# Reordering the prologue of a one-core AdaLN + LoRA-FFN kernel: table split, chunk sums, late copies and two stores

## The chip, the cores and the metric

The kernel runs on one core of one Trainium2 chip. The metric is device microseconds (us) of one execution. Before the change the median of three runs is 183.14 us (182.26 to 183.59). The engines are called PE (TensorE, matmuls; PEld is its weight load), DVE (VectorE), ACT (ScalarE), POOL (GpSimd) and SP (SyncE, which only issues DMAs here). Each runs its own instruction list in order; they meet at semaphores.

## The reference, cut to what matters

`x` is 128 samples of 32 channels by 512 values. A small network on `cond_128` gives each sample 8 softmax weights, and from them its own 32x32 channel mix and 32 biases. The mixed rows go through a base projection, a rank-16 LoRA with 8 experts whose weights are a sparsemax, and the result is added to `x`.

```
h   = gelu(gelu(cond @ W0 + b0) @ W1 + b1)
att = softmax(h @ W2 + b2)                      # 128 x 8
agg_w, agg_b = sum_k att[:, k] * (weight[k], bias_k[k])
y   = agg_w @ x + agg_b                         # per sample, 32 x 512
w   = sparsemax(y @ W_router.T + b_router)      # 8 experts
out = x + y @ W_base.T + b_base + sum_e w_e * (y @ lora_A[e]) @ lora_B[e]
```

## The kernel before, in words

The 4096 rows of `x` are 32 tiles of 128 rows (4 samples each); tile t lies in `xs[:, t]` and is stored from there. `proj` holds base projection, LoRA A and router as four chunks of 128 input features by 648 columns (`proj_raw[:, c]`, `raw(c)`). Precision is kept by splitting operands into a high and a low part (`proj_hi`/`proj_lo`, `y_hi`/`y_lo`, `lb_hi`/`lb_lo`, `gT_hi`/`gT_lo`) and multiplying three of the four pairs.

**Loads.** SP issues all loads from one queue in this order: `cond`, chunk 0 of `proj`, `wk` (the table of the 8 mixing matrices, 96x512), chunk 1, constants, chunks 2 and 3, tiles 1 and 2, `lora_b`, tile 0, the base bias, tiles 3 to 5 (L228 to L241).

**Prologue.** PE warms up on zeros (L579), does the two layers and the logits (L581 to L587) with single `first_tile(c, h)` pieces in between; these multiply the raw first tile, unmixed, with half h of chunk c (two hardware matmuls a piece) and add up in PSUM to `v0`. DVE casts chunk 0 (L430), adds the logits' bias and takes the maximum (L433, L435), splits the table into terms (`wk_signed` L438, `wk_terms` L440), then normalizes the softmax (L443 to L450) that ACT has exponentiated (L369). PE transposes `att` (L593), DVE copies it (`attT`, L453), PE multiplies it with the table (`aggregate`, L597). DVE and ACT lay the result out as block-diagonal mixing matrices for the first 8 tiles (`mixm`, L460 and L355, 8 copies each); the rest is kept in `agg_late` (L392, L531) and laid out later by `late_mix` (L206).

**Column sums.** POOL adds the four chunks one after the other (`proj_sum`, L281, L285, and L289 in two halves); PE multiplies the sum with ones (L611), DVE copies the small part (`csum_small`, L473). Only then does POOL make the router bias (`router_bias`, L296 and L300) and behind it the low parts of chunks 2 and 3 (`lo_proj`, L276); chunk 1's it makes ahead of that, chunk 0's is DVE's (L426).

**Main loop.** In turn t PE waits for `y_lo` of tile t, runs 24 `project` matmul pairs (L630; chunk c waits in turn 1 for its high and low parts), a transposition of g and the LoRA output of an earlier tile in between (L641), and mixes tile t+2 (L615). DVE does the routing of tile t (`route`, L494 to L510), the low part of tile t+2 (L477) and the output sum (`finish`, L517); ACT the high part (L320), the transposition of g by DMA (L340 to L349) and a scaled row (L329); POOL adds that row and the base bias to `xs` (L269, L272). `lb_lo` (L534) stands in DVE's turn 1 ahead of its `late_mix` copies, which ACT and DVE make two each in turns 2 to 5; PE waits for them all before it mixes tile 8, in turn 6 (L682).

**End.** The last tile is stored in a middle part (SP) and two outer parts (both ACT, L417 and L418), the last but one in two halves (SP L250, ACT L420).

Of the kernel before, what the change touches and what calls it, by code (L numbers as in the profile page):

```python
# [8 lines left out]
ALU = mybir.AluOpType  # L9
# [4 lines left out]
P = 128  # L14
# [5 lines left out]
def adaln_ffn_program(nc: bass.Bass, x, cond, wk, proj, b_row, lora_b, consts, out):  # L20
# [32 lines left out]
    with ctx:  # L53
# [10 lines left out]
        y_lo = sb("y_lo", [P, 2, C, P], F32R)  # L64
        proj_raw = sb("proj_raw", [P, C, 2 * HALF + P])
        proj_sum = sb("proj_sum", [P, 2, HALF])
        v0 = sb("v0", [P, 2, HALF])
        proj_hi = sb("proj_hi", [P, C, 2, HALF], F32R)
        proj_lo = sb("proj_lo", [P, C, 2, HALF], F32R)
# [116 lines left out]
        proj_hi_done = [sem(f"proj_hi_done{c}") for c in range(C)]  # L186
        csum_mm, wk_split, warm_r_set = sem("csum_mm"), sem("wk_split"), sem("warm_r_set")
        csum_small_done, csum_base_done = sem("csum_small_done"), sem("csum_base_done")
        proj_added, proj_sum_done = sem("proj_added"), sem("proj_sum_done")
        v0_mm, v0_done = sem("v0_mm"), sem("v0_done")  # L190
        proj_lo_done = [sem(f"proj_lo_done{c}") for c in range(C)]
        lb_hi_done, lb_lo_done = sem("lb_hi_done"), sem("lb_lo_done")
# [21 lines left out]
        @block.sync  # L214
        def _(sp):
            def load(t):
                sp.dma_start(xs[:, t, :], x_t[t]).then_inc(x_in[t], 16)

            def store(t):
                sp.wait_ge(out_done, t + 1)  # L220
                sp.dma_start(out_t[t], xs[:, t, :]).then_inc(stored, 16)

            w = proj.shape[1] // C

            def load_proj(c):
                sp.dma_start(proj_raw[:, c, :], proj[:, c * w:(c + 1) * w]).then_inc(proj_in[c], 16)

            sp.dma_start(cond_sb[:, :], cond).then_inc(cond_in, 16)  # L228
            load_proj(0)
            sp.dma_start(wk_raw[:, :], wk).then_inc(wk_in, 16)  # L230
            load_proj(1)
            sp.dma_start(const_sb[:, :], consts).then_inc(const_in, 16)
            load_proj(2)
            load_proj(3)
            load(1)
            load(2)
            sp.dma_start(lb_raw[:, :], lora_b).then_inc(lb_in, 16)
            load(0)
            sp.dma_start(b_base[:, :], b_row.broadcast_to([P, D])).then_inc(b_row_in, 16)
            for t in range(3, AHEAD):  # L240
                load(t)  # L241
            for t in range(LAST - 1):
                if t + AHEAD < TILES:
                    load(t + AHEAD)
                store(t)
            xs_last = xs[:, LAST:TILES + 1, :].rearrange("p t d -> p (t d)")
            sp.wait_ge(mid_done, 1)
            sp.dma_start(mid(out_t[LAST]), mid(xs_last)).then_inc(stored, 16)
            sp.wait_ge(half_done, 1)
            sp.dma_start(out_t[LAST - 1][:, 0:BH], xs[:, LAST - 1, 0:BH]).then_inc(stored, 16)  # L250
            sp.wait_ge(stored, 16 * (TILES + 3))

        @block.gpsimd
        def _(pool):
# [24 lines left out]
            pool.wait_ge(proj_in[0], 16)  # L279
            pool.wait_ge(proj_in[1], 16)  # L280
            nc.gpsimd.tensor_tensor(proj_sum[:, :, :], raw(0), raw(1), ALU.add).then_inc(proj_added, 1)  # L281
            for c in range(2, C - 1):
                pool.wait_ge(proj_in[c], 16)
                pool.wait_ge(proj_added, c - 1)
                nc.gpsimd.tensor_tensor(proj_sum[:, :, :], proj_sum[:, :, :], raw(c), ALU.add).then_inc(proj_added, 1)  # L285
            pool.wait_ge(proj_in[C - 1], 16)
            pool.wait_ge(proj_added, C - 2)
            for h in range(2):
                nc.gpsimd.tensor_tensor(proj_sum[:, h, :], proj_sum[:, h, :], raw(C - 1)[:, h, :], ALU.add).then_inc(proj_sum_done, 1)  # L289

            def router_bias(tiles, done):

# [24 lines left out]
        def _(act):  # L317
# [78 lines left out]
            for t in range(1, LAST - 1):  # L396
                hi_y(t + 2)
                if t - 1 in BY_DMA:
                    join_g(t - 1)
                if t in BY_DMA:  # L400
                    part_g(t)
                scale_csum(t + 1)
                if t not in BY_DMA:
                    hi_gT(t, ps_gT(t), t + 1)
                if 2 <= t <= 5:
                    for j, s in quadrants[2 * t - 4:2 * t - 2]:
                        cp = late_mix(nc.scalar.copy, j, s)
                    if t == 5:
                        cp.then_inc(mixm_act, 1)
            scale_csum(LAST)  # L410
            hi_gT(LAST, ps_gT_last, LAST)
# [2 lines left out]
            row = out_t[LAST].rearrange("p (h n) -> p h n", h=2)  # L414
            xs_last = xs[:, LAST:TILES + 1, :].rearrange("p t d -> p (t d)")
            act.wait_ge(outer_done, 1)
            act.dma_start(row[:, 0, 0:QUARTER], outer(xs_last)[:, 0]).then_inc(stored, 16)  # L417
            act.dma_start(row[:, 1, BH - QUARTER:BH], outer(xs_last)[:, 1]).then_inc(stored, 16)  # L418
            act.wait_ge(half_done, 2)
            act.dma_start(out_t[LAST - 1][:, BH:D], xs[:, LAST - 1, BH:D]).then_inc(stored, 16)  # L420
# [2 lines left out]
        def _(dve):  # L423
            def lo_proj(c):
# [3 lines left out]

            dve.wait_ge(proj_in[0], 16)
            nc.vector.tensor_copy(proj_hi[:, 0, :, :], raw(0)).then_inc(proj_hi_done[0], 1)  # L430
            dve.wait_ge(lg_mm, 1)
            dve.wait_ge(cond_in, 16)
            nc.vector.tensor_tensor(lg[:, :], ps_lg, b2, ALU.add).then_inc(soft, 1)  # L433
            dve.wait_ge(soft, 1)
            nc.vector.tensor_reduce(nmx[:, :], lg[:, :], AX_X, ALU.max, negate=True).then_inc(soft, 1)  # L435

            dve.wait_ge(wk_in, 16)
            nc.vector.tensor_scalar(wk_signed[:, :], wk_raw[:, :], sign[0:ROWS], None, ALU.mult).then_inc(wk_split, 1)  # L438
            dve.wait_ge(wk_split, 1)
            nc.vector.scalar_tensor_tensor(wk_terms[:, :], wk_raw[:, :], is_lo[0:ROWS], wk_signed[:, :].bitcast(F32),  # L440
                                           ALU.mult, ALU.add).then_inc(wk_split, 1)
            dve.wait_ge(exp_done, 1)
            nc.vector.reciprocal(rsum[:, :], esum[:, :]).then_inc(soft, 1)  # L443
            dve.wait_ge(soft, 3)
# [6 lines left out]
                                           ALU.mult, ALU.subtract).then_inc(att_done, 1)  # L451
            dve.wait_ge(att_mm, 1)
            nc.vector.tensor_copy(attT[:, :], ps_attT).then_inc(attT_done, 1)  # L453

            quadrants = [(j, s) for j in range(OG // 2, OG) for s in range(SPT)]

# [63 lines left out]
            for t in range(LAST - 1):  # L520
# [8 lines left out]
                if t == 0:  # L529
                    late = slice(P // 2, P)  # L530
                    nc.vector.tensor_copy(agg_late[late], ps_agg[late, :, SPT * EARLY:]).then_inc(agg_dve, 1)  # L531
                elif t == 1:
                    dve.wait_ge(lb_hi_done, 1)
                    nc.vector.tensor_tensor(lb_lo[:, 0:D], lb_raw[:, :], lb_hi[:, 0:D].bitcast(F32),  # L534
                                            ALU.subtract).then_inc(lb_lo_done, 1)
                    dve.wait_ge(mixm_zeroed, 2)
                    dve.wait_ge(agg_dve, 1)
                elif t <= 5:
                    for j, s in quadrants[2 * t - 4:2 * t - 2]:
                        cp = late_mix(nc.vector.tensor_copy, j, s)  # L540
                    if t == 5:
                        cp.then_inc(mixm_dve, 1)
                if t - 1 in LATE:
                    finish(t - 1)
# [19 lines left out]
        def _(pe):  # L564
# [23 lines left out]
            first_tile(0, 1)  # L588
            first_tile(1, 0)
            first_tile(1, 1)  # L590
            pe.wait_ge(att_done, 1)
            pe.wait_ge(const_in, 16)
            nc.tensor.transpose(ps_attT, att[:, :, :, :].bitcast(F32).rearrange("p g n k -> p (g n k)"), ident).then_inc(att_mm, 1)  # L593
            first_tile(2, 0)
            def aggregate(n, ps):
                q, at = slice(n // 4 * CH, n // 4 * CH + CH), n % 4 * P
                return nc.tensor.matmul(ps, wk_terms[q, at:at + P], attT[q, :], start=True, stop=True)  # L597
# [4 lines left out]
            for n in range(NG):  # L602
                mm = aggregate(n, ps_agg[:, n, :])
            mm.then_inc(agg_mm, 1)
            first_tile(2, 1)
            for h in range(2):
                first_tile(3, h)
            pe.wait_ge(ones_set, 1)
# [162 lines left out]
```

## Time and profile before

| | us |
|---|---|
| median of three runs | 183.14 (183.59, 183.14, 182.26) |
| the profiled execution's own time | 183.92 |
| its span, first to last instruction | 182.1 |
| PE busy in it | 175.3 (96%) |
| PE weight loads busy | 170.3 (94%) |
| DVE / ACT / POOL busy | 110.0 / 84.2 / 98.2 |
| mean granted TensorE clock | 0.989 of full |

Busy shares are averages over a prologue and a loop with different limits. The chain that ended last is made of PE for 91% of the span, DVE for 4%, ACT for 2%; the loop's `project` line alone is 55%. The rows of the last section below are from this one execution, and times in them count from the start of its span.

### The profile page before, as it was taken

What the parts mean: (1) busy time and instruction counts of PE and PEld (TensorE: products, weight loads), DVE (VectorE), ACT (ScalarE), POOL (GpSimd) and SP (SyncE); (2) the same over time, 40 slices, a digit from 0 to 9 for tenths busy, and PEclk for the clock granted to TensorE, in tenths of its full rate; (3) what the DMA queues carried; (4) which work ended last, traced back from release to release, by engine and by line L of the source; (5) the groups of instructions that cost most, each with busy time, mean ns of one, the idle gap of its engine ahead of it and who ended that gap; (6) DMA issues with size and microseconds to landing.
All of it is one profiled execution on the core that took longest, in us unless ns stands there. A gap on an engine that the chain in (4) does not pass through costs nothing.

```text
span 182.1 us, 3420 instructions
## 1 busy us (share of the span) xinstructions
PE 175.3 (96%) x1243; PEld 170.3 (94%) x1243; DVE 110.0 (60%) x386; ACT 84.2 (46%) x181; POOL 98.2 (54%) x87
## 2 busy tenths in 40 slices
PE   7799999999899999999999999999999999999992
PEld 7357999999799999999999999999999999999992
DVE  0765777876645566655555566655555666555583
ACT  3756534677455445433455445433455345433410
POOL 8594994555424555544444555544444555547560
PEclk9969999999999999999999999999999999999999
DMA  6992004344314434433343433332344334220205
GB/s 187 378 322 86 4 14 131 115 130 119 102 58 133 131 115 131 131 88 103 86 133 130 129 115 134 109 107 92 98 130 131 127 121 131 72 76 10 105 4 173
DMA packets 18704, 21.36 MB, mean 117 GB/s; under 512 B 8992, under 2 KB 9888, under 8 KB 18688
## 3 DMA queue, kind: packets, MB, share of 16 engines
q1 hardware_dynamic: 10480, 19.08, 31.5%
q10 hardware_dynamic: 8208, 2.07, 4.9%
q8 instruction: 10, 0.16, 0.5%
q14 instruction: 6, 0.05, 0.1%
HBM read 10.98 MB, written 8.39 MB: 106 GB/s over the span
## 4 chain that ended last, share of the span: by engine, by line
PE 91%; DVE 4%; ACT 2%; ACTq 1%; issue 0%; DVEq 0%; POOL 0%; POOLq 0%
PE ps_o L630 55%; PE ps_y L615 15%; PE ps_o L641 11%; PE ps_o L573 3%; PE ps_o L696 2%; PE ps_o L567 2%; DVE wk_terms L440 1%; DVE lb_lo L534 1%; ACTq L342 1%; PE ps_o L655 1%; PE ps_o L611 1%; ACT mixm L206 1%; PE ps_o L702 0%; ACT ab_row L329 0%; DVE y_lo L477 0%
## 5 line engine op out<-in xcount | busy, mean ns | idle before, releaser
L269 POOL TENSOR_TENSOR xs<-xs,ab_row 128x512 f32<-128x512 f32 x32 | 40.9, 1277 | 67.4 <-ACT ab_row L329 67.4
L630 PE MATMUL ps_o<-proj_hi,y_hi 128*128 128x324 f32 x240 | 58.0, 323 | 0.0
L630 PE MATMUL ps_o<-proj_lo,y_hi 128*128 128x324 f32 x240 | 55.1, 311 | 0.0
L630 PE MATMUL ps_o<-proj_hi,y_lo 128*128 128x324 f32 x240 | 54.9, 310 | 0.0
L517 DVE TENSOR_TENSOR xs<-ps_o,xs 128x512 f32<-128x512 f32 x30 | 20.7, 691 | 46.0 <-PE ps_o L641 46.0
L272 POOL TENSOR_TENSOR xs<-xs,b_base 128x512 f32<-128x512 f32 x32 | 41.3, 1291 | 4.9 <-POOL xs L269 0.5
L630 PEld LDWEIGHTS ps_o<-proj_lo,y_hi 128*128 128x128 f32 x240 | 40.5, 188 | 0.0
L630 PEld LDWEIGHTS ps_o<-proj_hi,y_lo 128*128 128x128 f32 x240 | 40.4, 188 | 0.0
L329 ACT ACTIVATE ab_row<-csum,abias 128x512 f32<-128x512 f32 x32 | 23.2, 724 | 34.3 <-issue 34.2
L320 ACT CAST y_hi<-ps_y 128x512 fp32r<-128x512 f32 x31 | 18.2, 587 | 44.5 <-PE ps_y L615 44.5
L630 PEld LDWEIGHTS ps_o<-proj_hi,y_hi 128*128 128x128 f32 x240 | 38.2, 189 | 0.0
L615 PE MATMUL ps_y<-mixm,xs 128*128 128x128 f32 x248 | 32.8, 275 | 0.7 <-ACT mixm L206 0.7
L615 PEld LDWEIGHTS ps_y<-mixm,xs 128*128 128x128 f32 x248 | 31.3, 191 | 1.3 <-ACT mixm L206 0.9
L477 DVE TENSOR_TENSOR y_lo<-ps_y,y_hi 128x512 fp32r<-128x512 f32 x31 | 21.4, 691 | 2.2 <-ACT y_hi L320 2.1
L641 PE MATMUL ps_o<-lb_hi,gT_hi 128*128 128x256 f32 x62 | 17.3, 279 | 0.2 <-DVE lb_lo L534 0.2
L641 PE MATMUL ps_o<-lb_lo,gT_hi 128*128 128x256 f32 x62 | 17.1, 276 | 0.0
L641 PE MATMUL ps_o<-lb_hi,gT_lo 128*128 128x256 f32 x62 | 17.1, 276 | 0.0
L347 ACT COPY gT<-gT_parts 128x256 uint16<-128x256 uint16 x27 | 13.3, 493 | 0.1
L641 PEld LDWEIGHTS ps_o<-lb_hi,gT_hi 128*128 128x128 f32 x62 | 11.6, 188 | 0.4 <-DVE lb_lo L534 0.4
L641 PEld LDWEIGHTS ps_o<-lb_hi,gT_lo 128*128 128x128 f32 x62 | 11.6, 188 | 0.0
L641 PEld LDWEIGHTS ps_o<-lb_lo,gT_hi 128*128 128x128 f32 x62 | 11.6, 188 | 0.0
L340 ACT COPY g_parts<-g 128x256 uint16<-128x256 uint16 x27 | 10.9, 402 | 0.2 <-DVE g L510 0.2
(100 smaller groups left out, 163.7 us busy)
## 6 DMA issues: line engine op xcount, KB each, us to landing
xs<-x_in_dram SPq DMA_DIRECT2D x32, 256.0 KB, 3.0
out_dram<-xs SPq DMA_DIRECT2D x30, 256.0 KB, 2.0
proj_raw<-proj_dram SPq DMA_DIRECT2D x4, 388.0 KB, 4.5
gT_parts<-g_parts ACTq DMA_TRANSPOSE x27, 2.3
lb_raw<-lora_b_dram SPq DMA_DIRECT2D x1, 256.0 KB, 5.8
b_base<-b_row_dram SPq DMA_DIRECT2D x1, 256.0 KB, 6.7
cond_sb<-cond_dram SPq DMA_DIRECT2D x1, 206.0 KB, 2.6
wk_raw<-wk_dram SPq DMA_DIRECT2D x1, 192.0 KB, 3.9
```

The lines of the kernel that those rows point to most:

```text
L269: nc.gpsimd.tensor_tensor(xs[:, t, :], xs[:, t, :], ab_row[:, t % 2, :], ALU.add).then_inc(x_ab_done, 1)
L272: nc.gpsimd.tensor_tensor(xs[:, t, :], xs[:, t, :], b_base[:, :], ALU.add).then_inc(x_sum_done, 1)
L320: nc.scalar.copy(y_hi[:, t % 2, :, :], ps_y(t % 2)).then_inc(y_hi_done, 1)
L329: nc.scalar.activation(ab_row[:, t % 2, :].rearrange("p (h n) -> p h n", h=2), csum_base, ACT.Copy, scale=abias[:, t, :]).then_inc(ab_row_ ...
L340: nc.scalar.copy(g_parts[:, p, :, :], g[:, p, :].bitcast(U16).rearrange("p (n h) -> p h n", h=2)).then_inc(parted, 1)
L347: nc.scalar.copy(gT[:, p, :].bitcast(U16).rearrange("p (n h) -> p h n", h=2), gT_parts[:, p, :, :]).then_inc(joined, 1)
L477: nc.vector.tensor_tensor(y_lo[:, t % 2, :, :], ps_y(t % 2), y_hi[:, t % 2, :, :].bitcast(F32), ALU.subtract).then_inc(y_lo_done, 1)
L517: nc.vector.tensor_tensor(xs[:, t, :].rearrange("p (h n) -> p h n", h=2), ps_base(t), xs[:, t, :].rearrange("p (h n) -> p h n", h=2), ALU. ...
L573: mm = nc.tensor.matmul(ps_out(0)[:, h, 0:HALF], proj_raw[:, c, 2 * HALF:], proj_raw[:, c, h * HALF:(h + 1) * HALF], start=(c == 0), stop= ...
L615: return nc.tensor.matmul(ps[:, c, :], xs[:, t, c * P:(c + 1) * P], mixm[:, t, :], start=True, stop=True)
L630: mm = nc.tensor.matmul(ps_half(t, h), a[:, t % 2, c, :], b[:, c, h, :], start=(m < 2), stop=(m >= 6 * C - 2), skip_group_check=True)
L641: mm = nc.tensor.matmul(ps_base(t)[:, h], a[:, t % 2, :], b[:, h * BH:(h + 1) * BH], start=False, stop=(n == 2), skip_group_check=True)
```

## The change

Five edits. (1) DVE splits the table ahead of the logits' bias and maximum, not behind them. (2) POOL adds chunks 0 and 1 only; DVE adds chunks 2 and 3 into a new buffer `proj_sum_b`, behind its copy of the transposed softmax; POOL adds the two sums in two halves. (3) PE does half 0 of chunk 2 ahead of the transposition, and half 1 of chunk 2 ahead of the aggregation. (4) `lb_lo` goes from DVE's turn 1 to turn 0, and all late copies, on ACT and DVE, from turns 2 to 5 into turns 1 to 4. (5) One of the two outer stores goes from ACT's queue to SP's.

```diff
 # SP
             sp.dma_start(mid(out_t[LAST]), mid(xs_last)).then_inc(stored, 16)
+            row = out_t[LAST].rearrange("p (h n) -> p h n", h=2)
+            sp.wait_ge(outer_done, 1)
+            sp.dma_start(row[:, 0, 0:QUARTER], outer(xs_last)[:, 0]).then_inc(stored, 16)
             sp.wait_ge(half_done, 1)
 # POOL
             nc.gpsimd.tensor_tensor(proj_sum[:, :, :], raw(0), raw(1), ALU.add).then_inc(proj_added, 1)
-            for c in range(2, C - 1):
-                pool.wait_ge(proj_in[c], 16)
-                pool.wait_ge(proj_added, c - 1)
-                nc.gpsimd.tensor_tensor(proj_sum[:, :, :], proj_sum[:, :, :], raw(c), ALU.add).then_inc(proj_added, 1)
-            pool.wait_ge(proj_in[C - 1], 16)
-            pool.wait_ge(proj_added, C - 2)
+            pool.wait_ge(proj_added, 1)
+            pool.wait_ge(proj_added_b, 1)
             for h in range(2):
-                nc.gpsimd.tensor_tensor(proj_sum[:, h, :], proj_sum[:, h, :], raw(C - 1)[:, h, :], ALU.add).then_inc(proj_sum_done, 1)
+                nc.gpsimd.tensor_tensor(proj_sum[:, h, :], proj_sum[:, h, :], proj_sum_b[:, h, :],
+                                        ALU.add).then_inc(proj_sum_done, 1)
 # ACT
-                if 2 <= t <= 5:
-                    for j, s in quadrants[2 * t - 4:2 * t - 2]:
+                if t <= 4:
+                    for j, s in quadrants[2 * t - 2:2 * t]:
                         cp = late_mix(nc.scalar.copy, j, s)
-                    if t == 5:
+                    if t == 4:
                         cp.then_inc(mixm_act, 1)
...
             act.wait_ge(outer_done, 1)
-            act.dma_start(row[:, 0, 0:QUARTER], outer(xs_last)[:, 0]).then_inc(stored, 16)
             act.dma_start(row[:, 1, BH - QUARTER:BH], outer(xs_last)[:, 1]).then_inc(stored, 16)
 # DVE
             nc.vector.tensor_copy(proj_hi[:, 0, :, :], raw(0)).then_inc(proj_hi_done[0], 1)
-            dve.wait_ge(lg_mm, 1)
             dve.wait_ge(cond_in, 16)
-            nc.vector.tensor_tensor(lg[:, :], ps_lg, b2, ALU.add).then_inc(soft, 1)
-            dve.wait_ge(soft, 1)
-            nc.vector.tensor_reduce(nmx[:, :], lg[:, :], AX_X, ALU.max, negate=True).then_inc(soft, 1)
             dve.wait_ge(wk_in, 16)
             nc.vector.tensor_scalar(wk_signed[:, :], ...).then_inc(wk_split, 1)
             dve.wait_ge(wk_split, 1)
             nc.vector.scalar_tensor_tensor(wk_terms[:, :], ...).then_inc(wk_split, 1)
+            dve.wait_ge(lg_mm, 1)
+            nc.vector.tensor_tensor(lg[:, :], ps_lg, b2, ALU.add).then_inc(soft, 1)
+            dve.wait_ge(soft, 1)
+            nc.vector.tensor_reduce(nmx[:, :], lg[:, :], AX_X, ALU.max, negate=True).then_inc(soft, 1)
             dve.wait_ge(exp_done, 1)
...
             nc.vector.tensor_copy(attT[:, :], ps_attT).then_inc(attT_done, 1)
+            dve.wait_ge(proj_in[2], 16)
+            dve.wait_ge(proj_in[3], 16)
+            nc.vector.tensor_tensor(proj_sum_b[:, :, :], raw(2), raw(3), ALU.add).then_inc(proj_added_b, 1)
...
                 if t == 0:
                     nc.vector.tensor_copy(agg_late[late], ...).then_inc(agg_dve, 1)
-                elif t == 1:
                     dve.wait_ge(lb_hi_done, 1)
                     nc.vector.tensor_tensor(lb_lo[:, 0:D], ...).then_inc(lb_lo_done, 1)
                     dve.wait_ge(mixm_zeroed, 2)
                     dve.wait_ge(agg_dve, 1)
-                elif t <= 5:
-                    for j, s in quadrants[2 * t - 4:2 * t - 2]:
+                elif t <= 4:
+                    for j, s in quadrants[2 * t - 2:2 * t]:
                         cp = late_mix(nc.vector.tensor_copy, j, s)
-                    if t == 5:
+                    if t == 4:
                         cp.then_inc(mixm_dve, 1)
 # PE
             first_tile(1, 1)
+            first_tile(2, 0)
             pe.wait_ge(att_done, 1)
             pe.wait_ge(const_in, 16)
             nc.tensor.transpose(ps_attT, ...).then_inc(att_mm, 1)
-            first_tile(2, 0)
+            first_tile(2, 1)
...
             mm.then_inc(agg_mm, 1)
-            first_tile(2, 1)
             for h in range(2):
                 first_tile(3, h)
```

## Rows read from the trace of the kernel before

**Rows 1.** The chain of waits, 5 to 50 us: start us, us, what ran.

```profile
6.02 0.18 DVE lg L433
...
6.38 0.40 DVE wk_signed L438
...
6.81 1.93 DVE wk_terms L440
...
9.48 0.32 PE ps_y L593
...
10.95 3.50 PE ps_o L573 x6
14.45 1.09 PE ps_o L611 x4
15.54 0.89 PE ps_y L615 x8
...
18.41 1.79 PE ps_o L630 x12
...
25.84 0.97 PE ps_o L641 x6
```

**Rows 2.** Busy time by stretch: window, its length, busy us, then the granted clock (PEclk).

```profile
7.90:9.40 1.50, 0.00 (x0) 0.00 (x0) 1.43 (x4) 0.70 (x2) 1.36 (x2) 1.00 1.03 392
...
11.00:14.00 3.00, 3.00 (x6) 1.98 (x7) 2.78 (x12) 2.53 (x9) 2.50 (x3) 0.50 1.00 302
```

**Rows 3.** Timeline of DVE, 4.7 to 27 us: start us, us, what [idle before it].

```profile
11.00 2.27 DVE L460 COPY mixm<-ps_o 32x64 f32<-32x64 f32 x8 [0.89 <-PE ps_o L597]
...
14.18 0.83 DVE L426 TENSOR_TENSOR proj_lo<-proj_raw,proj_hi 128x648 fp32r<-128x648 f32 x1
...
15.58 0.30 DVE L473 COPY csum<-ps_o 128x136 f32<-128x136 f32 x1 [0.56 <-PE ps_o L611]
...
17.70 0.16 DVE L494 TENSOR_TENSOR ps_o<-ps_o,zb 128x8 f32<-128x8 f32 x1
...
18.98 0.29 DVE L510 TENSOR_TENSOR g<-hb,ps_o 128x128 f32<-128x128 f32 x1
...
24.37 1.42 DVE L534 TENSOR_TENSOR lb_lo<-lb_raw,lb_hi 128x512 fp32r<-128x512 f32 x1
```

**Rows 4.** Timeline of POOL, 4.7 to 27 us.

```profile
6.63 1.56 POOL L281 TENSOR_TENSOR proj_sum<-proj_raw 128x648 f32<-128x648 f32 x1 [1.89 <-DMA proj_raw<-proj_dram]
...
10.30 1.69 POOL L289 TENSOR_TENSOR proj_sum<-proj_sum,proj_raw 128x324 f32<-128x324 f32 x2
...
16.79 3.11 POOL L276 TENSOR_TENSOR proj_lo<-proj_raw,proj_hi 128x648 fp32r<-128x648 f32 x2
...
23.95 1.29 POOL L272 TENSOR_TENSOR xs<-xs,b_base 128x512 f32<-128x512 f32 x1
```

**Rows 5.** Timeline of ACT, 4.7 to 10.5 us: the exponential and the reading of its sum.

```profile
6.97 0.25 ACT L369 ACTIVATE ps_y<-lg,nmx 128x8 f32<-128x8 f32 x1
7.16 0.19 ACT L369 ACTIVATION_READ_ACCUMULATOR ps_y<-lg,nmx 128x1 f32 x1
```

**Rows 6.** Timeline of SP's queue, 0 to 9 us.

```profile
1.65 0.42 SPq L230 DMA_DIRECT2D wk_raw<-wk_dram  x1
...
3.05 0.91 SPq L226 DMA_DIRECT2D proj_raw<-proj_dram  x2
```

**Rows 7.** DMA issues by line: count, KB each, us from issue to landing.

```profile
wk_raw<-wk_dram SPq DMA_DIRECT2D x1, 192.0 KB, 3.9
```

**Rows 8.** The tile proj_raw: us from issue to landing over its four chunks.

```profile
DMA to landing us min/median/max: 3.6/4.5/5.2
```

**Rows 9.** Timeline of PE, 43 to 50 us: the mixing of tile 8.

```profile
48.95 1.16 PE L615 MATMUL ps_y<-mixm,xs 128*128 128x128 f32 x8 [0.68 <-ACT mixm L206]
```

**Rows 10.** Timeline of ACT's queue, 178 us to the end.

```profile
179.64 0.44 ACTq L420 DMA_DIRECT2D out_dram<-xs  x1
```

**Rows 11.** Timeline of DVE, 178 us to the end.

```profile
178.65 0.74 DVE L561 TENSOR_TENSOR xs<-ps_o,xs 128x256 f32<-128x256 f32 x2
```

More of the change, by code:

```diff
@@ L66, in adaln_ffn_program @@
         proj_sum = sb("proj_sum", [P, 2, HALF])
+        proj_sum_b = sb("proj_sum_b", [P, 2, HALF])
         v0 = sb("v0", [P, 2, HALF])
@@ L188, in adaln_ffn_program @@
         csum_small_done, csum_base_done = sem("csum_small_done"), sem("csum_base_done")
-        proj_added, proj_sum_done = sem("proj_added"), sem("proj_sum_done")
+        proj_added, proj_added_b, proj_sum_done = sem("proj_added"), sem("proj_added_b"), sem("proj_sum_done")
         v0_mm, v0_done = sem("v0_mm"), sem("v0_done")
```

## The prediction

> **What bounds the kernel now.** I read the engine shares first: PE holds the chain for nearly the whole span, so a change pays where PE waits or runs slowly, and nowhere else. Next the chain of waits over the prologue, to find those places. PE does not start turn 1's projections before 18.41 [rows 1]. On the way there are two losses. The softmax reaches PE only at 9.48, since `wk_terms` (6.81, 1.93 long) stands on DVE between the logits' maximum and the normalizing [rows 1]; PE did nothing from 7.90 to 9.40, its granted clock then still 1.00 [rows 2]. Behind that, six `first_tile` matmuls take 3.50, 0.58 each, where four of the column sum, equally wide, take 1.09, 0.27 each [rows 1]; in 11 to 14 the granted clock is 0.50, the 1.2 GHz level [rows 2]. That is 3.50 - 6 x 0.27 = 1.9 us lost to the clock, after an idle stretch. Later come two small waits: `lb_lo` ends at 25.79 [rows 3], just before the LoRA matmuls at 25.84 [rows 1], and tile 8's mixing waits 0.68 for ACT's last late copy [rows 9].
>
> **The table.** `wk` is issued at 1.65 [rows 6] and lands 3.9 later [rows 7], at 5.55. `wk_signed` takes 0.43 (6.38 to 6.81 [rows 1]), so `wk_terms` can begin at 6.00. How long does it take alone? Above by the 1.93 seen [rows 1]; below by 0.55, from this: POOL's add ran 6.63 to 8.19 [rows 4] and `wk_terms` ended 0.55 behind it, at 8.74; `lb_lo`, also two SBUF inputs, ended 0.55 behind POOL's add of 23.95 to 25.24 [rows 3, 4]. Both look held up until POOL is through. I take 0.66, that is `lo_proj(0)`'s 0.83 for 648 columns [rows 3] scaled to 512; POOL's add came only at 6.63 [rows 4], when the table is all but done. So `wk_terms` ends near 6.66. The Trainium skill (SBUF — State Buffer, "Who interferes with whom") says that such a DVE instruction and a GpSimd instruction that reads SBUF exclude each other for a whole instruction, and that the one issued first wins. By that rule the first start decides; if the rows were plain sharing, the 1.93 could stay whole. The two 0.55 endings agree with the rule.
>
> The logits' bias and maximum take 0.36 (6.02 to 6.38 [rows 1]), the exponential with its sum 0.38 (6.97 to 7.35 [rows 5]; ACT was ready by 6.97), the rest up to PE 0.74 (8.74 to 9.48 [rows 1]): 6.66 + 0.36 + 0.38 + 0.74 and three short hops is 8.2. PE meanwhile does half 0 of chunk 2 from 7.90 [rows 2] for 0.55, until 8.45; its chunk is issued from 3.05 [rows 6] and lands 4.5 to at most 5.2 later [rows 8], 7.55 to 8.25. So PE transposes at 8.45, not 9.48, with no gap: **1.03 earlier**. From there to the end of the aggregation it is 1.47 as before (9.48 to 10.95 [rows 1], one `first_tile` piece in it either way): 9.92.
>
> **The clock.** With the idle 1.5 us gone I take it that the clock does not fall. Two pieces are left behind the aggregation, not three: 4 x 0.275 = 1.10, until 11.02, where the kernel before is at 14.45 [rows 1]. **3.43 earlier** by now, 0.55 of it for the moved piece.
>
> **The chunk sums.** DVE is free 0.89 ahead of its `mixm` copies, from 10.11, 0.63 behind the start of the transposition [rows 1, 3]; in the new place that is 9.08. `proj_sum_b` costs 0.83 (as `lo_proj(0)`, same shape [rows 3]) and POOL, waiting for it, doesn't dispute it: 9.91. Its cover is those 0.89; without it, the `mixm` copies slip by what sticks out, up to 1.7 if `lb_lo`'s doubling came back. Chunk 3, the last of the two issued from 3.05 [rows 6], is there by 8.7 at 5.2 [rows 8]. POOL's halves take 1.69 [rows 4]: 9.95 to 11.65. PE's sums follow at 11.02 and 11.70, until 12.25. The `mixm` copies, 2.27 [rows 3], run 9.97 to 12.24, so mixing begins at 12.30, before at 15.54 [rows 1]: 3.24 earlier; 0.2 is given back because now the copies and POOL end last, not PE.
>
> **Up to turn 1.** From mixing to the first projection it was 2.87 (15.54 to 18.41 [rows 1]), all PE: 15.17. DVE's and ACT's work beside it (`csum_small`, `y_lo`) must keep within that; DVE does its four bias copies (until 13.1) and `lo_proj(0)`, then `csum_small` (0.30), done near 14.3, where it was 15.88 [rows 3]: only 1.6 earlier. POOL hangs on that: chunk 3's low part ends at 19.90 [rows 4], 4.02 behind it, so now at 18.32. PE wants chunk 3 after 18 pairs, at 15.17 + 1.79 + 0.11 + 0.90 = 17.97 (rate from [rows 1]), and waits 0.35 to 0.4: **a new wait**, leaving 2.85. Routing of tile 0 (1.57, 17.70 to 19.27 [rows 3]) starts when POOL's bias is done, about 15.25, and gives g by 16.85, in time for PE's transposition at 16.96.
>
> **Turn 2.** `lb_lo` now stands ahead of routing 1 on DVE. It is done by 20.4 at worst price 1.42 [rows 3]; PE wants it near 22.8, so the wait and slow start vanish: six LoRA matmuls took 0.97 [rows 1], at loop rate 0.68, and 0.15 of idling went ahead: **0.44**. Queued behind it, routing 1 slips about 1.1 and with it `y_lo` of tile 3, wanted only at 25.3. Sum so far 3.29.
>
> **Late copies.** One turn earlier, ACT's last copy ends some 5.1 us ahead of tile 8's mixing, not behind it: **0.68** [rows 9]. ACT's and DVE's load a turn is the same as in the old turns.
>
> **The end.** ACT issues the last store at 179.64 [rows 10], though its data were ready at 178.65 + 0.74 = 179.39 [rows 11]: the earlier store's issue held it. With one fewer on ACT, **0.22**; SP's own half store is ready about when the extra issue ends.
>
> **Sum.** 3.29 + 0.68 + 0.22 = 4.19 off the profiled execution's 183.92: 179.7. That execution is 0.8 above the median of the runs, which differ by 1.3 among themselves, about what the slow-clock stretch costs; part of that may be the stretch falling differently, part the profile. I say **179.5**.
>
> **Rival 1: the clock falls all the same.** For: no row shows that the idle alone brought it about. Against: the idle 1.5 us is all that PE did differently ahead of the fall [rows 2], and it is gone. With 0.50 for another 3.4 us from the aggregation's end, the two pieces take 2.34, the sums one half slow: mixing at 13.95, not 12.30; the wait for chunk 3 vanishes, so 1.25 is lost: 181.0.
>
> **Rival 2: the early table split does not happen early.** If `wk_terms` starts after POOL's add at 6.63, it is held until 8.74, and everything of the softmax follows behind: 8.74 + 0.36 + 0.38 + 0.74 = 10.2 or later, 0.8 later than before. It is decided at 0.6 us of delay in `wk`. Against: `wk` and chunk 1 come down one queue in order, so a late table makes POOL late too. PE then idles 1.8, the clock falls as now; mixing at about 15.75, LoRA's 0.44, the late copies and the end stay: 182.7. The skill's rule of the first issue is this rival's mechanism.
>
> **Rival 3: a late copy still ends last.** ACT starts turn 1 late, because g of tile 1 comes behind `lb_lo`. If the lag survives to tile 8, the 0.68 stays: 180.4.
>
> **Rival 4, slower: the clock stays low.** PE's waits between 11 and 13 come in small pieces; if these hold it at the 1.2 GHz level on through turns 1 and 2, each us there costs half a us. It equals the median of before at about 6.9 us of it, and is over 1% slower from 10.5 (until about 20); twelve give 185.7. Against: in the kernel before the clock rose after the six matmuls, which it did back to back [rows 1].
>
> **How the numbers follow.** Forecast 0.64, rival 1 0.17, rival 2 0.08, rival 3 0.07, rival 4 0.04. The forecast's own range is 178.5 (the wait for chunk 3 absent, the 0.8 whole) to 180.6; taking in rivals 1 and 3 with the clock's full 1.9, the range is 178.5 to 181.7. One per cent, about what a measurement tells from no change, is 1.83: under 181.31 is faster. Faster 0.77 (forecast, rival 3 and a good third of rival 1), same 0.19 (the rest of rival 1, rival 2), slower 0.04.
>
> **What would show it.** Right: `wk_terms` near 0.7 long and ended before 7; PE without a gap at 8 to 9; granted clock 1.00 in 9 to 15; `first_tile` at 0.27 a matmul; first projection near 15.2; a wait of some 0.4 for `proj_lo` inside turn 1; no wait at tile 8. Wrong: `wk_terms` beginning at or behind 6.6; a 0.50 window; `mixm` copies on DVE starting later than ACT's; routing 1 holding PE in turn 2 or 3.

## The result, and the profile after

The changed kernel takes 181.38 us in the median of 13 runs (180.88 to 181.70), the kernel before, on the same chip, 183.14 (181.97 to 184.36): a ratio of 0.9917, interval 0.9889 to 0.9944. It is 1.76 us faster where 3.64 was forecast (183.14 to 179.5), so within 1%. The profiled execution's own time is 181.31, its span 179.4; it stood 183.92 and 182.1 before.

First the chain of waits of the kernel after (start us, us, what), which answers to [rows 1]:

```profile
5.48 1.08 PE ps_o L575 x2
...
6.79 2.38 PE ps_o L575 x8
9.17 0.11 PE ps_y L596
...
12.19 1.52 POOL proj_lo L280
...
17.28 1.60 POOL proj_lo L280
18.88 0.14 issue
19.02 1.13 PE ps_o L632 x6
...
23.71 0.71 PE ps_o L643 x6
...
25.31 0.89 PE ps_y L617 x8
...
28.87 0.84 PE ps_o L643 x6
...
35.77 0.89 PE ps_y L617 x8
...
56.44 0.89 PE ps_y L617 x8
```

PE reaches the transposition without a gap, but at 9.17, not at the forecast 8.45. From 12.19 to 18.88 the chain runs over POOL, not PE. The LoRA matmuls that waited in [rows 1] at 25.84 no longer wait (23.71), while those of the next turn take 0.84. Then the windows (window, length, PE busy, ..., granted clock), as in [rows 2]:

```profile
7.90:9.40 1.50, 1.50 (x8) 0.99 (x6) 0.62 (x3) 1.04 (x2) 0.16 (x1) 1.00 1.03 384
...
11.00:14.00 3.00, 3.00 (x16) 1.96 (x15) 2.76 (x12) 2.90 (x10) 2.70 (x3) 1.00 1.01 319
```

The idle 1.5 us of PE is gone, and so is the clock of 0.50 between 11 and 14. The DVE timeline, which answers to [rows 3]:

```profile
5.38 0.48 DVE L434 TENSOR_SCALAR wk_signed<-wk_raw,cond_sb 96x512 fp32r<-96x512 f32 x1 [0.21 <-DMA wk_raw<-wk_dram]
5.90 0.75 DVE L436 SCALAR_TENSOR_TENSOR wk_terms<-wk_raw,cond_sb,wk_signed 96x512 fp32r<-96x512 f32 x1
...
9.52 0.82 DVE L456 TENSOR_TENSOR proj_sum_b<-proj_raw 128x648 f32<-128x648 f32 x1
...
27.56 1.12 DVE L489 TENSOR_TENSOR gT_lo<-gT,gT_hi 128x128 fp32r<-128x128 f32 x1
```

and that of POOL, as in [rows 4]:

```profile
6.44 1.62 POOL L285 TENSOR_TENSOR proj_sum<-proj_raw 128x648 f32<-128x648 f32 x1 [1.69 <-DMA proj_raw<-proj_dram]
10.48 1.70 POOL L289 TENSOR_TENSOR proj_sum<-proj_sum,proj_sum_b 128x324 f32<-128x324 f32 x2 [2.42 <-DVE proj_sum_b L456]
12.15 1.55 POOL L280 TENSOR_TENSOR proj_lo<-proj_raw,proj_hi 128x648 fp32r<-128x648 f32 x1
14.96 0.44 POOL L297 TENSOR_TENSOR zb<-abias,csum 128x32 f32<-128x32 f32 x2 [1.26 <-issue]
...
27.25 1.29 POOL L276 TENSOR_TENSOR xs<-xs,b_base 128x512 f32<-128x512 f32 x1
```

`wk_terms` takes 0.75 instead of 1.93 and is over at 6.65. POOL idles 2.42 for DVE's sum. The late copies no longer hold tile 8: PE's chain from 35.77 on has no wait, where [rows 9] shows 0.68. The last store is issued at 176.92, just after its data (176.14 + 0.75 = 176.89), where [rows 10, 11] lie 0.25 apart.

The landmarks are nearly those forecast, about 0.7 late. But the four turns from 35.77 to 56.44 take 5.167 each, and in the kernel before they took 5.140, 10.28 over two in its chain of waits:

```profile
32.85 0.89 PE ps_y L615 x8
...
43.13 0.90 PE ps_y L615 x8
```

And the runs of the kernel before are not of one kind. Over all comparisons of this study it ran 107 times:

| runs of the kernel before | from | to | median |
|---|---|---|---|
| 74 | 181.56 | 182.94 | 182.30 |
| 27 | 183.14 | 184.46 | 184.00 |
| 6 | 185.51 | 185.99 | |

The profiled execution of before, 183.92, is of the middle group, and every term of the forecast was read from it. The mean granted clock is on record for 94 of the 107. It is 0.989 to 0.991, as in the profiled execution (0.989), in 8 of 20 runs of the middle group and in all 6 of the last; in the other 12 of the middle group, and in all 68 of the largest, it is 0.996 to 1.000.

### The profile page after: what moved, and what is told of

It reads as the page before. It is cut to its first block, busy times and chain, and to the rows that moved or that the text cites. A ratio compares the mean times of both kernels' runs of the same rounds, so it can differ in the third digit from the quotient of the medians.

```text
span 179.4 us, 3420 instructions
## 1 busy us (share of the span) xinstructions
PE 175.1 (98%) x1243; PEld 171.0 (95%) x1243; DVE 111.1 (62%) x387; ACT 84.1 (47%) x181; POOL 96.8 (54%) x86
## 4 chain that ended last, share of the span: by engine, by line
PE 93%; POOL 3%; issue 2%; DVE 1%; DVEq 0%; POOLq 0%
PE ps_o L632 58%; PE ps_y L617 14%; PE ps_o L643 12%; PE ps_o L575 2%; PE ps_o L698 2%; POOL proj_lo L280 2%; PE ps_o L569 2%; DVE mixm L463 1%; PE ps_o L704 0%; PE ps_y L583 0%; DVE xs L559 0%; PE ps_y L586 0%; POOL zb L297 0%; PE ps_o L600 0%; PE ps_o L638 0%
## 5 line engine op out<-in xcount | busy, mean ns | idle before, releaser
L276 POOL TENSOR_TENSOR xs<-xs,b_base 128x512 f32<-128x512 f32 x32 | 41.9, 1308 | 4.6
```

Of the source, the lines that this page charges most:

```text
L276: nc.gpsimd.tensor_tensor(xs[:, t, :], xs[:, t, :], b_base[:, :], ALU.add).then_inc(x_sum_done, 1)
```

## The experiments

Two theories. **A, the race:** DVE's `wk_terms` and POOL's first add contend; who starts first is settled by the DMA landings of each execution, and only the loser's executions hold the long `wk_terms` and the low clock. **B, placement:** the new buffer moves others in memory and each loop turn gets longer. The rival of both: what was forecast is there and later waits on POOL eat it up.

### Placement

**e0_after_again**: the changed kernel again, beside e1, e2 and e3.

> The changed kernel once more, beside the others on one chip. Both theories: 181.4 (180.9 to 181.7), six LoRA matmuls of the loop 0.70 to 0.71 us. What differs from run to run, by theory A (the time at which the granted clock first rises): a profile whose first rise is near 4 us shows the transposition near 8.5, one near 6.8 shows it near 9.2, as the first profile did.

Measured: 181.41 (12 runs), ratio 0.9926 (0.9894 to 0.9957) against 182.54, the median of 35 runs of the kernel before. Its profile doesn't bear out what was expected of the clock's first rise: the clock rose at 5.57, between the two cases named, and the transposition came at 9.55, later than in either; there PE had stood until chunk 1 landed at 7.54, and the softmax too was ready only at 9.50.

**e1_sum_b_last**: the new buffer declared last.

```diff
-        proj_sum_b = sb("proj_sum_b", [P, 2, HALF])      # ahead of v0, proj_hi, ...
         gT_lo = ...
+        proj_sum_b = sb("proj_sum_b", [P, 2, HALF])
```

> Only the place of the new buffer proj_sum_b changes: it is declared behind all other SBUF buffers, so that these lie where they lay before the change. Theory P (placement: the 2,592 bytes shift lb_hi, lb_lo, gT_hi and gT_lo from multiples of 64 bytes to 32 beyond one, and the LoRA matmuls read them slower): six LoRA matmuls of the loop fall from 0.705 to 0.68 us, a turn from 5.165 to 5.14, the whole by about 0.8 us, to 180.6. Rival Q (the loop's matmuls are slower by what runs beside them, late copies or stores at other times): 0.705 stays, 181.4.

Measured: 180.73 (12 runs), ratio 0.9897 (0.9863 to 0.9931), 0.68 below e0 on the same chip. The chain of waits of e1, in the loop:

```profile
35.88 0.89 PE ps_y L617 x8
...
39.44 0.68 PE ps_o L643 x6
...
56.44 0.89 PE ps_y L617 x8
```

The turn is 5.14 again (20.56 over four), and the six LoRA matmuls 0.68 instead of 0.71.

**e2_before_pad**: the kernel before, with an unused buffer of the same size in that place.

```diff
         proj_sum = ...
+        sb("pad", [P, 2, HALF])
```

> The kernel before with an unused buffer of 2,592 bytes declared where the change declares proj_sum_b, and nothing else. Theory P: six LoRA matmuls of the loop rise from 0.68 to 0.705 us and the time by 0.8 us over the kernel before, about 183.9. Rival Q: 0.68 and the same time as before.

Measured: 183.12 (12 runs), ratio 1.0028 (0.9994 to 1.0063). The median, 0.58 above 182.54 where 0.8 was expected, cannot be told from no change; the chain can:

```profile
34.34 0.71 PE ps_o L642 x6
...
39.51 0.71 PE ps_o L642 x6
```

5.17 a turn in a kernel that differs by an unused buffer alone. So the place costs 0.027 a turn, about 0.7 in the 27 turns or so that follow, as e1 measured (0.68). Theory B is shown.

**e9_aligned**: e1 with each row of `proj_hi` and `proj_lo` padded from 324 to 336 values, so that it starts at a multiple of 64 bytes. **e11_three_aligned**: the same padding on e10 (below).

```diff
-        proj_hi = sb("proj_hi", [P, C, 2, HALF], F32R)
+        HP = -(-HALF // 16) * 16
+        proj_hi_all = sb("proj_hi", [P, (2 * C + 1) * HP], F32R)   # rows of HP, HALF used; proj_lo alike
```

> The changed kernel with proj_sum_b declared last, and the rows of proj_hi and proj_lo padded from 324 to 336 columns a half, so that every half begins at a multiple of 64 bytes (before: 0, 16, 32 and 48 beyond one). Theory P2 (the matmul's start address costs, as for lb_hi): a project matmul of the loop falls from 0.1485 us start to start by 3 to 6 ns, 24 of them a turn, a turn from 5.14 to 5.0 to 5.07, the whole to 176 to 178.5. Rival (only the LoRA operands' place mattered, or 324 columns cost as much from any start): 0.1485 and 180.7.

> The kernel e10_three with the padded rows of e9_aligned. Theory P2: as much below e10_three as e9_aligned is below the same kernel with rows of 324. Rival: the same as e10_three.

Measured: 181.40 (12 runs), ratio 0.9943 (0.9918 to 0.9968); e11 181.24, 0.9936 (0.9909 to 0.9962). Nothing became faster: e9 is 0.67 above e1, e11 0.66 above e10. The chain of e9:

```profile
30.98 0.89 PE ps_y L623 x8
...
36.15 0.89 PE ps_y L623 x8
```

The slow 5.17 is back although the padding moves all that lies behind it by 3,456 bytes, a multiple of 64: the idea that the place within 64 bytes is what counts is refuted. Four single runs of the kernel before followed, each with one unused buffer or one buffer moved: **p1_pad_gT** (2,592 bytes ahead of `gT_hi` alone), **p2_lb_moved** (`v0` behind `lb_lo`, so that `proj` and `lb` move alone), **p3_pad_64** and **p4_pad_1024** (64 and 1,024 bytes behind `proj_sum`).

```diff
+        sb("pad", [P, 2, HALF])      # p1: ahead of gT_hi
+        v0 = sb("v0", [P, 2, HALF])  # p2: behind lb_lo instead of behind proj_sum
+        sb("pad", [P, 16])           # p3: behind proj_sum
+        sb("pad", [P, 256])          # p4: behind proj_sum
```

> The kernel before with an unused buffer of 2,592 bytes just ahead of gT_hi, so that of what PE reads gT_hi and gT_lo alone move. If it is the stationary operand's place: turns of 5.167 us, LoRA matmuls 118 ns start to start. If it is the moving operand's: 5.140 and 113.6.

> The kernel before with v0 declared behind lb_lo, so that proj_hi, proj_lo, lb_raw, lb_hi and lb_lo lie 2,592 bytes lower and all else where it was. If it is the moving operand's place: turns of 5.167 us. If it is the stationary operand's: 5.140.

> The kernel before with an unused buffer of 64 bytes where the change declares proj_sum_b. If only the place within 64 bytes counted (theory P, which the padded rows speak against): 5.140. If a coarser place counts and 64 bytes cross its edge: 5.167.

> The kernel before with an unused buffer of 1,024 bytes there: each of gT_hi and gT_lo moves by its own length. 5.140 if the place repeats within 1,024 bytes, 5.167 if it is coarser or if a buffer now straddles an edge.

Own times 184.56, 182.37, 184.65 and 182.47, of one run each; the turn is read from the chains. That of p3 and, below it, that of p4:

```profile
63.27 0.71 PE ps_o L642 x6
...
68.44 0.71 PE ps_o L642 x6
```

```profile
61.76 0.68 PE ps_o L642 x6
...
66.90 0.68 PE ps_o L642 x6
```

64 bytes cost the whole 0.027 (5.17), 1,024 bytes nothing (5.14); over many turns p1 has 5.147 and p2 5.160. In the LoRA matmuls themselves, the start-to-start time is 116.0 ns in p1 and 116.8 in p2, against 113.6 in the kernel before. So the places of gT (the stationary operand) and of `lb` (the moving one) both count, and shifting everything by 1,024 bytes changes nothing. Which relation between them is the bad one stays open.

### The race and the clock

**e3_before_filled**: the kernel before with twelve warm-up matmuls on zeros (`keep_busy(12)`) behind `first_tile(1, 1)`, so that PE does not idle.

```diff
             first_tile(1, 1)
+            keep_busy(12)
```

> The kernel before with twelve warm-up matmuls (zeros, about 1.5 us at 0.122 each) in PE's idle stretch ahead of the transposition; the softmax chain stays. Theory C (the clock falls after that idle stretch, in about half of the runs of the kernel before, and costs 1.9 us where it does): no granted clock of 0.50 before 15 us, first_tile matmuls 0.27 each, and all runs in the lower of the two groups of the kernel before, 182.0 to 182.6, none over 183. Rival (the two groups have another cause): groups at 182.3 and 184.0 as before.

Measured: 182.39 (12 runs), ratio 0.9985 (0.995 to 1.002). Nine runs at 181.98 to 182.60, one at 183.75, two at 185.97 and 186.02; the profile is of the last, one of the two slowest. Its DVE timeline does not fit the simple story, in which the loser pays once:

```profile
7.16 1.72 DVE L438 TENSOR_SCALAR wk_signed<-wk_raw,cond_sb 96x512 fp32r<-96x512 f32 x1
...
8.92 1.95 DVE L440 SCALAR_TENSOR_TENSOR wk_terms<-wk_raw,cond_sb,wk_signed 96x512 fp32r<-96x512 f32 x1
```

Beside it the POOL timeline of e3:

```profile
7.04 1.56 POOL L281 TENSOR_TENSOR proj_sum<-proj_raw 128x648 f32<-128x648 f32 x1 [2.29 <-DMA proj_raw<-proj_dram]
8.75 1.58 POOL L285 TENSOR_TENSOR proj_sum<-proj_sum,proj_raw 128x648 f32<-128x648 f32 x1
```

DVE lost twice here, which was not foreseen: POOL started 0.12 ahead of `wk_signed`, which ended 0.28 behind POOL's end (8.88 and 8.60), and `wk_terms` was held by the second add in the same way (10.87 and 10.33). A double loss with the clock's fall would explain the third group of before (185.51 to 185.99, all six with a mean clock like e3's 0.990) too, but none of its runs was profiled. PE's windows in it:

```profile
9.50:11.50 2.00, 0.50 (x5) 0.29 (x3) 1.93 (x4) 0.00 (x0) 1.86 (x2) 1.00 1.04 339
...
13.30:16.50 3.20, 3.20 (x7) 1.99 (x6) 2.95 (x13) 2.40 (x10) 0.63 (x1) 0.50 0.44 170
```

The filling did not reach: after 9.50 PE is busy 0.50 of 2.00, and the clock falls to 0.50. So this run cannot say whether the fill alone would keep the clock, and the expectation that all runs would lie in the lower group did not come true. The single runs above do say what goes with what. The DVE timeline of p3, where POOL's add began at 6.67, then its window (PE busy 3.00, clock 0.50):

```profile
6.72 2.05 DVE L441 SCALAR_TENSOR_TENSOR wk_terms<-wk_raw,cond_sb,wk_signed 96x512 fp32r<-96x512 f32 x1
```

```profile
11.50:14.50 3.00, 3.00 (x7) 1.76 (x7) 2.76 (x12) 2.44 (x10) 2.03 (x2) 0.50 1.00 360
```

and the DVE timeline of e2, where POOL's add began only at 7.38:

```profile
6.82 0.75 DVE L441 SCALAR_TENSOR_TENSOR wk_terms<-wk_raw,cond_sb,wk_signed 96x512 fp32r<-96x512 f32 x1
```

Whenever `wk_terms` began ahead of POOL's add it took 0.75 (e2, e4, e5, p2); whenever behind, 1.93 to 2.06 (before, e3, p1, p3, p4). In all ten profiles with DVE's order of the change it took 0.75. The Trainium skill (SBUF — State Buffer, "Who interferes with whom") has this as an exclusive lock that goes to the first to issue, for a whole instruction, and lists `tensor_scalar` among the operations that can take part. The starts and lengths here agree.

With the order of before, the clock fell to 0.50 in the losers before, p1, p3 and e3, and in none of the winners; the three with a single loss and the fall took 183.92, 184.56 and 184.65 in all, the winners e2 and p2 182.46 and 182.37. That is about the distance between the two larger groups. But p4 lost, and its clock held:

```profile
11.50:14.50 3.00, 3.00 (x13) 2.17 (x14) 2.74 (x12) 2.85 (x11) 2.56 (x3) 1.00 1.01 356
```

It took 182.47, so a lost race without the fall lies in the largest group. The kernel before, with the same loop turn of 5.14, also lost and took 183.92: 1.45 is what went with the fall in this pair. p4's clock first rose at 6.2, that of before, p1 and p3 at 4.0 to 4.6; but that of e3 rose at 6.4 and fell all the same. Nor does the length of the idle stretch ahead of the transposition decide: 1.57 to 1.61 in the four with the fall, 1.76 in p4. Every trace with the fall had lost the race; what else the fall takes was not tried by itself and stays open.

So the groups are explained in part only. The fall is on record in 8 of 20 runs of the middle group; what lengthened the other 12, at full clock, is not known. One run of e1 (182.28) and one of e11 (182.57), with DVE's order of the change and full clock, also lie 1.3 to 1.6 above the median of their kernel. How many of the 107 lost the race cannot be said.

What an execution of the old order without the fall looks like, e2's chain of waits shows:

```profile
12.52 1.52 POOL proj_lo L277
...
19.24 1.13 PE ps_o L631 x6
...
23.94 0.69 PE ps_o L642 x6
...
25.52 0.89 PE ps_y L616 x8
```

The way into turn 1 runs over POOL there as in the kernel after, with the same wait of 0.16 ahead of 19.24; the LoRA matmuls of turn 2 do not wait; and turn 2's mixing starts at 25.52 (e4 25.85, p2 25.89, p4 26.34), where the profiled execution of before is at 27.70, the kernel after at 25.31 and e0 at 25.93.

**e5_table_late**: e1 with edit 1 undone, DVE's order as before.

```diff
+            dve.wait_ge(lg_mm, 1)
+            nc.vector.tensor_tensor(lg[:, :], ps_lg, b2, ALU.add).then_inc(soft, 1)
+            ...                      # nmx, as before, ahead of
             dve.wait_ge(wk_in, 16)
```

> The changed kernel with proj_sum_b declared last and the table split put back behind the logits' maximum; all else as changed. Theory R: the race is back: in the runs in which chunk 1 lands before wk_terms starts, wk_terms lasts 1.9 instead of 0.75, the softmax is 1.1 to 2 later and a group of slower runs appears, 1 to 2.5 above the rest; the other runs stay near 180.7. Rival S (the table's place costs every run the same): one group, shifted.

Measured: 181.40 (12 runs), ratio 0.992 (0.9889 to 0.9952), 0.67 above e1, which ran in another comparison; the two ratios' intervals overlap. Three runs lie at 180.47 to 180.84 and nine at 181.38 to 182.20. The profile had won the race (`wk_terms` at 6.88, 0.75 long, POOL at 7.41). Two kinds of runs with the old order agree with theory A in part: the distance is about 0.9, below the forecast 1 to 2.5, and the mean clock of all twelve is 0.998 to 1.000, so the fall is in none; none of the nine was profiled.

### Late copies and the store

**e4_late_store**: edits 4 and 5 alone, on the kernel before.

```diff
-                if 2 <= t <= 5:                      # ACT; DVE alike, lb_lo at t == 0
-                    for j, s in quadrants[2 * t - 4:2 * t - 2]:
+                if t <= 4:
+                    for j, s in quadrants[2 * t - 2:2 * t]:
+            sp.dma_start(row[:, 0, 0:QUARTER], outer(xs_last)[:, 0]).then_inc(stored, 16)   # SP, not ACT
```

> The kernel before with only two of the five edits: lb_lo and the late copies one turn earlier, and one outer store on SP's queue. Theory R (the kernel before comes in two groups of runs, near 182.2 and near 184.1, since DVE's wk_terms and POOL's first add race for the shared port and the landing of chunk 1 decides; these two edits do the same for either): both groups stay and both move by 0.68 for tile 8's wait and 0.2 for the last store, 0.9 in all, to 181.3 and 183.2; up to 0.4 more in the upper one, where lb_lo held PE. Rival (the late copies only pass the wait on, the store too): 0.3 or less.

Measured: 181.19 (12 runs), ratio 0.9938 (0.9901 to 0.9975) against 182.65. Eight runs lie at 180.69 to 181.24, four at 182.46 to 182.78: both groups of the kernel before, each about 1.2 earlier (medians 181.12 and 182.74, against 182.30 and 184.00). The chain of e4 at tile 8:

```profile
45.68 0.89 PE ps_o L631 x6
46.57 0.89 PE ps_y L616 x8
```

No wait (45.68 + 0.89 = 46.57), and the eight matmuls take 0.89; before they took 1.16, a slow start behind the 0.68 of [rows 9], which adds 0.27 to the forecast 0.90.

### The column sums, chunk 2 and POOL's chain

**e6_half_behind** undoes edit 3 on e1, **e8_sums_pool** edit 2 (POOL adds all four chunks again), **e7_csum_first** puts `csum_small` ahead of `lo_proj(0)` on DVE.

```diff
+            first_tile(2, 0)         # e6: behind the transposition, and (2, 1) behind the aggregation
-            nc.vector.tensor_tensor(proj_sum_b[:, :, :], raw(2), raw(3), ALU.add)      # e8
+            lo_proj(0)               # e7: behind csum_small, not ahead of it
```

> The changed kernel with proj_sum_b declared last and PE's order of before (half 0 of chunk 2 behind the transposition, half 1 behind the aggregation). Theory T (with the softmax early, PE itself is what the transposition waits for, so the half put ahead of it costs its 0.55): transposition 0.3 to 0.55 earlier, POOL's last low part as much earlier, the whole 0.3 to 0.5 faster than 180.7. Rival U (the half fills idle time, as forecast): 0 to 0.5 slower. If POOL's chain does not begin with the transposition, nothing either way.

> The changed kernel with proj_sum_b declared last and unused, and POOL adding all four chunks as before. Theory V (DVE's sum comes behind the transposed softmax, so POOL's two halves start no earlier than when POOL does all by itself): POOL's low part of chunk 1 begins within 0.3 of 12.2, where it begins now, and the time stays at 180.7. Rival W (the split frees POOL, as forecast): that low part and all behind it 0.5 or more later, the time 0.3 to 0.5 longer.

> The changed kernel with proj_sum_b declared last, and on DVE csum_small ahead of its low part of chunk 0. Theory X (POOL's last low part is what project of chunk 3 waits for in turn 1, and POOL stands 1.26 for csum_small): POOL's wait shrinks by 0.8 to about 0.4, its last low part is ready 0.8 earlier, PE no longer waits in turn 1, 0.3 to 0.4 faster than 180.7. Rival Y (PE's own work ends just as late): no more than 0.1.

Measured, 6 runs each: e6 180.49, ratio 0.9881 (0.9839 to 0.9923); e8 180.28, 0.9873 (0.983 to 0.9916); e7 180.22, 0.9884 (0.9845 to 0.9922). None of the three can be told from e1's 0.9897 by its ratio, so what follows is read from the traces. In e6 PE waits for the softmax again, and its clock stayed at full speed:

```profile
8.98 0.31 PE L595 MATMUL ps_y<-const_sb,att 128*96 128x128 f32 x1 [0.63 <-DVE att L450]
```

So an idle 0.63 did no harm. The transposition comes 0.32 earlier than in e1 (9.30), turn 1's mixing 0.14 (20.16 for 20.30): edit 3 was worth nothing that shows. In e8 POOL is earlier without DVE's help:

```profile
9.86 1.70 POOL L293 TENSOR_TENSOR proj_sum<-proj_sum,proj_raw 128x324 f32<-128x324 f32 x2
11.51 1.55 POOL L280 TENSOR_TENSOR proj_lo<-proj_raw,proj_hi 128x648 fp32r<-128x648 f32 x1
```

Its halves start at 9.86, in the kernel after at 10.48, where POOL sits through 2.42 of waiting; turn 1's last projections start at 18.59 and not 19.02. The low part of chunk 1 begins at 11.51 and not at 12.15; theory V had no difference there, W a later start. Much of the gap lies in the kernel after alone, though, where DVE's sum came behind a late transposition. Counted from the start of POOL's first add, the halves start 4.04 later there, 3.40 to 3.59 in e0, e1, e5, e6, e7 and e9, which split the sum too, and 3.40 to 3.71 in e8, e10, e11 and e12, where POOL adds alone. So edit 2 gained nothing; that it was a loss is not shown. In e7 POOL's wait ahead of the router bias falls from 1.26 to 0.39, and turn 1 has no wait left in the chain:

```profile
17.82 1.89 PE ps_o L632 x12
19.70 0.89 PE ps_y L617 x8
```

The twelve run through and the mixing follows at once. Together: **e12_two** is e1 with e7 and e8, **e10_three** with e6 as well.

> The changed kernel with proj_sum_b declared last, POOL adding all four chunks, PE's order of before and csum_small ahead of the low part of chunk 0; of the change the early table, the earlier late copies and the moved store are left. Theory: POOL's last low part no longer ends last, turn 1 has no wait: 179.8 to 180.1. Rival (the three gains are the same 0.3 us): 180.3.

> The changed kernel with proj_sum_b declared last and unused, POOL adding all four chunks, csum_small ahead of the low part of chunk 0, PE's order as changed. Theory: both shorten POOL's way to chunk 3's low part, of which only the last 0.35 showed as a wait, so together they give little more than one: 180.0 to 180.3. Rival (they add up): 179.8. If PE's order of before was what made the three-fold version slow, this one is 0.3 below its 180.58.

Measured, 6 runs each: e10 180.58, ratio 0.9898 (0.9861 to 0.9935); e12 180.31 (179.65 to 180.68), ratio 0.9847 (0.9794 to 0.9899). The gains do not add, and e10 missed its forecast of 179.8 to 180.1. e7 takes POOL out of turn 1's path (no wait there in e10 and e12 either), so that what e8 makes earlier on POOL, which in e8 itself still holds PE by 0.17, finds nothing left to shorten. e7, e8 and e12 beat both kernels, the changed one by about 1.1 us across comparisons, 0.7 of it the placement; they cannot be told apart.

## Why the prediction was wrong

**The table and the clock.** The mechanism was right: 0.75 for `wk_terms` against 0.66 forecast, no gap on PE, the clock at 1.00. The wrong step is the base. The 1.03, the 1.9 lost to the clock and turn 2's 0.44 were taken for the kernel's, but they are those of an execution that lost the race and in which the clock fell; the fall is on record in 14 of 94 runs. The LoRA wait of turn 2 stands in the four traces with the fall (before, p1, p3, e3) and not in e2, p2 and p4. Without the fall the old order reaches turn 2's mixing at 25.52 to 26.34, the changed kernel at 25.31 and 25.93: of the 3.29 forecast up to there, little is to be had in the common executions. The prediction saw that its execution was 0.8 above the median, put it down to "the stretch falling differently" or to the profile, and took off 0.2. Against the 182.30 of the larger group the change gains 0.9. By e4, edits 4 and 5 are worth about 1.2 of that, placement takes 0.7 back, and edits 1 to 3 are left with about 0.4; this is an estimate across comparisons. That 181.38 lies inside the range of 178.5 to 181.7 is luck: its upper end was set by the clock falling and a late copy, and neither happened.

**Up to turn 2, execution against execution.** Forecast 3.29 earlier; the mixing in turn 2 went from 27.70 (25.84 + 0.97 + 0.89 by [rows 1]) to 25.31, so 2.39. Of the missing 0.90, 0.72 is the transposition, 9.17 for 8.45: in this execution PE's clock first rose at 6.85 (4.0 in that of before), two `first_tile` matmuls at 5.48 took 1.08 instead of 0.55, and all behind stood later. That the late rise is the cause is read from these lines and not tested. The rest is the slow start behind the wait for chunk 3, 1.13 instead of 0.89 for six, less what that wait fell short of the forecast.

**The chunk sums** were costed at nothing because DVE had 0.89 free. DVE did; POOL had nothing to do while it waited 2.42, and its own chain (halves, low part of chunk 1, bias, low part of chunk 3) is the path into turn 1. That wait was named, with 0.35 to 0.4; it was 0.16 and the slow start. It was not new: e2, e4 and p2, with POOL's four adds, show the same path and a wait of 0.16 to 0.17. The prediction's execution hid it, because PE, slowed by the clock, came later there. e7 and e8 shorten that path.

**Not foreseen at all.** Placement: 0.027 a turn, about 0.7. And a wait for POOL in turn 3: DVE's `gT_lo` starts at 27.56, 0.31 behind POOL's add, and lasts 1.12, until 0.14 behind POOL's end (28.54); the LoRA matmuls then take 0.84 at 28.87, 0.13 more than the 0.71 of the turns behind. It is no effect of the change: in e2 `gT_lo` takes 1.06 and the LoRA matmuls 0.80 at the same place. The profiled execution of before is without it, as are the other three traces with the fall.

**Right.** Late copies (0.68, and 0.27 more for the slow start) and the end (about 0.22); turn 2's LoRA wait is gone, as it is in the old order without the fall. Rivals 1, 2, 3 and 4 did not come about in the profile after.

The sum against the profiled execution: -2.39 + 0.13 - 0.95 + 0.7 - 0.22 = -2.7; measured -2.7 between the spans, -2.61 between the times.

## What to carry to other kernels

Before pricing what a profile shows, ask whether its own time belongs to the common group of runs; a loss that only some executions have is worth its share of them, not its size. A path that such a loss hides is the next limit in all others, so read a profile of the common group too. Look at the start order of a two-input DVE instruction and a POOL instruction in the same stretch. A buffer declared in the middle shifts all behind it: declare it last, or compare the length of one loop turn before and after.

## What the runs showed of the hardware

The place of operands in memory changed the pitch of matmuls: in the loop LoRA matmuls (128x256) start every 113.6 to 113.8 ns in the kernel before, e1 and p4, every 117.7 in the kernel after, e0, e2, e9 and e11, 116.0 in p1, 116.8 in p2 and 119.0 in p3. The place of either operand counts, a shift of 64 bytes is enough, one of 1,024 has no effect; the `project` matmuls stay at 148.1 to 148.8. The landings of the loads vary between executions of the same kind of prologue: the table at 5.2 to 6.7, chunk 1 at 6.4 to 7.6, and the first rise of the granted clock at 4.0 to 6.85. A `tensor_scalar` with one memory input was held by POOL as well (`wk_signed` 1.72 in e3, 0.48 in the kernel after).
